# Recommendation tower: the spread of the next group behind the first ReLUs, its transposes behind layer 2

## The diff under test

ScalarE's spread of group g+1 stands in group g, behind the two first ReLUs of group g-1, and no longer behind the copy of z of group g-1. TensorE's first two parts of the transposes of group g+1 stand at the end of steps 3 and 4, behind layer 2 and the lookups of the step, and layer 2 of group g-1 stands in step 2 and no longer in step 3.

```diff
@@ -109,7 +109,7 @@
 
 LATE_FIRST = 22
 LATE_STEPS = 12
-LAYER1_AT, LAYER2_AT = (0, 1), 3
+LAYER1_AT, LAYER2_AT = (0, 1), 2
 Z_LOW_AT, H1_LOW_AT = 1, (2, 3)
 SPLIT_FROM = 2
 ROUND_AT = 2
@@ -465,7 +465,6 @@
             act.wait_ge(mlp_in, 16 * MLP_LOADS)
             spread_group(0, 0)
             copy_coef()
-            spread_group(1, 1)
             for g in range(GROUPS):
                 p = g % 2
                 for c in range(NC):
@@ -474,12 +473,12 @@
                             relu1(g - 1, i)
                     if g == SPLIT_FROM and c == ROUND_AT:
                         round_weights()
+                if g < GROUPS - 1:
+                    spread_group(g + 1, 1 - p)
                 if g > 0:
                     relu2(g - 1)
                     copy_y(g - 1)
                 copy_z(g, p)
-                if g < GROUPS - 2:
-                    spread_group(g + 2, p)
             for i in range(2):
                 relu1(GROUPS - 1, i)
             relu2(GROUPS - 1)
@@ -790,8 +789,6 @@
                     contract(g, p, c)
                     if c == 1:
                         transpose_values(g, 2)
-                    if g < GROUPS - 1 and c >= MC - 1:
-                        transpose_values(g + 1, c - (MC - 1))
                     for i in range(2):
                         if g > 0 and c == LAYER1_AT[i]:
                             layer1(g - 1, 1 - p, i)
@@ -799,6 +796,8 @@
                         layer2(g - 1)
                     for i in late_lookups(NC * g + c):
                         look_up(1, i)
+                    if g < GROUPS - 1 and c >= MC - 1:
+                        transpose_values(g + 1, c - (MC - 1))
                 if g > 0:
                     layer3(g - 1)
             m, p = GROUPS - 1, (GROUPS - 1) % 2
```

## The computation

```python
e = stack([tbl_s[ids[:, s]] for s in range(16)], axis=1)     # 2048 x 16 x 16
A = repeat(x0, 16, axis=1)                                   # x0: 2048 x 39 x 16
Bm = repeat(e, 39, axis=2).reshape(2048, 16 * 39, 16)
z = einsum('bnh,bnd,nk,khd,kd->bkh', A, Bm, alpha, w, hv)    # 2048 x 16 x 16
h = concatenate([z.reshape(2048, 256), dense_ctx], axis=1)
h = maximum(h @ W_top1 + b_top1, 0)                          # 512 wide
h = maximum(h @ W_top2 + b_top2, 0)                          # 256 wide
y = h @ W_top3                                               # 2048 x 1
```

## Where the time went without the edit

| | |
|---|---|
| median of 3 runs | 384.76 us |
| profiled execution | 384.27 us, span 382.5 us |
| TensorE matmul busy | 181.6 us (47%) |
| VectorE busy | 170.5 us (45%) |
| ScalarE busy | 81.1 us (21%) |
| GpSimd busy | 141.3 us (37%) |
| the 16-copy spread, mean of one copy | 330 ns |
| VectorE product, mean of one | 2281 ns |

### One profiled run, no edit

One profiled execution on the slowest core, in us unless ns is written; L12 is line 12 of the kernel. 1 busy time (PEld: TensorE's weight loads), 2 busy tenths in 40 slices (PEclk: granted clock), 3 DMA queues, 4 the chain that ended last, 5 costly groups with the idle time before them and its releaser, 6 DMA issues. The chain is left out here.

```text
span 382.5 us, 5619 instructions
## 1 busy us (share of the span) xinstructions
PE 181.6 (47%) x2426; PEld 137.7 (36%) x2426; DVE 170.5 (45%) x218; ACT 81.1 (21%) x219; POOL 141.3 (37%) x151
## 2 busy tenths in 40 slices
PE   1631100000000000000001998779998998988996
PEld 1621000000000000000000898556675776766775
DVE  4941000001000000000000787999998998988961
ACT  3277223000000000000000005304125425425222
POOL 3877777777777777777700000000000000000000
PEclk9965555555555555555555555668999999999999
DMA  8999994000000000000000000007272658658000
GB/s 261 250 228 237 231 284 130 7 6 7 6 7 7 7 7 7 6 7 7 6 1 0 2 3 3 2 2 159 64 161 63 136 115 191 137 126 182 2 0 3
DMA packets 12053, 29.23 MB, mean 76 GB/s; under 512 B 4317, under 2 KB 7261, under 8 KB 9981
## 3 DMA queue, kind: packets, MB, share of 16 engines
q1 hardware_dynamic: 5212, 20.22, 23.7%
q10 hardware_dynamic: 2160, 7.34, 6.6%
q0 software_dynamic: 4656, 1.32, 3.6%
HBM read 28.86 MB, written 0.01 MB: 75 GB/s over the span
## 5 line engine op out<-in xcount | busy, mean ns | idle before, releaser
L336 POOL DMA_INDIRECT e_all<-tbl,ids_sb x144 | 139.9, 971 | 48.2 <-issue 43.6
L659 PE MATMUL bank<-parts,onehot 125*128 125x48 bf16 x1024 | 54.9, 203 | 136.0 <-issue 122.3
L539 DVE TENSOR_SCALAR onehot<-ids_h,masks_sb 125x1024 bf16<-125x1024 f16 x128 | 54.2, 482 | 143.4 <-remote 141.9
L659 PEld LDWEIGHTS bank<-parts,onehot 125*128 125x128 bf16 x1024 | 47.4, 112 | 146.5 <-issue 128.1
L602 DVE TENSOR_TENSOR prod<-x_main,bank 128x2048 f32<-128x2048 f32 x32 | 72.5, 2281 | 0.8 <-PE bank L690 0.8
L427 ACT ACTIVATE spread<-e_all 128x128 f32<-128x128 f32 (+3 forms) x128 | 29.3, 330 | 170.6 <-DVE e_all L546 170.6
L700 PE MATMUL bank<-prod,coef 128*32 128x256 f32 x640 | 44.7, 400 | 7.5 <-DVE prod L602 7.5
L643 PE MATMUL bank<-prod,bsum_sb 128*32 128x32 f32 x128 | 9.1, 254 | 42.6 <-issue 42.6
L546 DVE TENSOR_REDUCE e_all<-bank 128x128 f32<-128x384 f32 x14 | 7.8, 554 | 46.1 <-remote 40.1
L700 PEld LDWEIGHTS bank<-prod,coef 128*32 128x32 f32 x640 | 17.4, 112 | 20.6 <-DVE prod L602 8.1
L707 PE MATMUL bank<-splits 128*128 128x256 f32 x96 | 24.2, 288 | 0.4 <-ACT splits L455 0.4
(11 more groups left out here) (52 smaller groups left out, 135.6 us busy)
## 6 DMA issues: line engine op xcount, KB each, us to landing
x_main<-x_m SPq DMA_DIRECT2D x16, 512.0 KB
x_last<-x_l SPq DMA_DIRECT2D x8, 1024.0 KB
prod<-ids_t ACTq DMA_DIRECT2D x14, 512.0 KB
e_all<-tbl,ids_sb POOLq DMA_INDIRECT x144
spread<-dense_t SPq DMA_DIRECT2D x8, 128.0 KB
prod<-small_tables SPq DMA_DIRECT2D x1, 512.0 KB, 4.9
w1z_sb<-w1z SPq DMA_DIRECT2D x1, 512.0 KB
w_sb<-w SPq DMA_DIRECT2D x1, 512.0 KB
```

The costliest lines, as they stand in the source:

```text
L336: pool.indirect_dma_start(out=e_all[:, t * E + s * D:t * E + (s + 1) * D], out_offset=None, in_=tables[s], in_offset=bass.IndirectOffsetOn ...
L539: dve.tensor_scalar(onehot[:, at % SLOTS, :], ids_h[:, n, a * HALF:(a + 1) * HALF], row_sb[:, i:i + 1], None, ALU.is_equal).then_inc(oneho ...
L659: last = pe.matmul(look_ps[turn % 2][:, t * PARTS * D:(t + 1) * PARTS * D], onehot[:, at % SLOTS, t * P:(t + 1) * P], parts[:, i, :, :].re ...
```

## Expected

No single engine bounds the kernel: a 14.20 us group has TensorE busy 13.20, VectorE 12.95. Groups 3 to 6 gain nothing net; of new waits in groups 0 to 2 and 7, 2 us last: 386.6 us, range 384.2 to 389.0.

## On the chip

Change in run time: +1.3%.

The changed kernel takes 390.55 us (median of 10 runs, 388.08 to 391.44), the kernel before 384.82 us beside it (10 runs, 382.94 to 388.43). The ratio is 1.0128, with a 95% interval of 1.009 to 1.0166: slower by 1.3%, and beyond the forecast range of 384.2 to 389.0 us.

A forecast was written before the change was run, and what follows sets the result against it.

The forecast's parts named there:

- the removed wait: Groups 3 to 6: VectorE's 1.13 us behind a late ReLU, then TensorE's 1.00 us, should vanish, at most about 4 us.
- it is spent again: Groups 3 to 6: new TensorE waits of about 0.4 and 0.6 us use up the gain in the same group.
- 13.2 us of work and about 1.0 us of new waits make about 14.2 us again: Groups 3 to 6: TensorE's work plus its new waits keep the group at about 14.2 us, against 14.20 before.
- a wait of 0.4 was forecast: Start of a group: TensorE waits about 0.4 us for VectorE's first product, ready 2.3 us after the transposes.
- forecast 0.6: TensorE waits 0.6 us for the subtraction of z, ready at about 5.2 us when TensorE comes at 4.6.
- part of this disappears in older waits: New waits of groups 0 to 2 and group 7 partly vanish in existing waits; 2 us last, 0.5%.
- waits of about 1 and 1.3 us: VectorE waits for the last lookup and four transposes: about 1 us in group 0, 1.3 us in group 1.
- about 1 us for group 7: Group 7 gets about 1 us of new waits and had none to lose.
- 2 us as lasting: Whole kernel: what remains of the new waits after part disappears in older ones, 2 us or 0.5%.

## Review

### Why the prediction was wrong

The direction was right (slower), the size was not: 386.6 us was forecast and 390.55 measured, against 384.82 before.

**The main cause of the outcome is TensorE's order.** The first transposes of the next group stand behind layer 2 and behind the lookups, and VectorE, which used to go into the next group without a pause, waits for them: 1.42 us ahead of group 1, 1.27 ahead of group 2 and 1.8 ahead of each of groups 4 to 7, 9.8 us in all in the profile. With TensorE's order changed alone the kernel took 389.23 us, with the same 14.65 us per group and the same length from the first spread to the end (154.8 us, changed kernel 154.9, before 148.5). Two further runs split the loss. With the transposes put back ahead of the lookups the kernel took 387.13 us: in its profile groups 0 to 2 fell from 59.59 us to 55.80 (before: 55.63), and groups 3 to 6 kept 58.63. With 0.96 us of layer 2 moved behind the transposes it took 387.53 us: groups 0 to 2 kept 59.56 us, and groups 3 to 6 fell from 58.62 us to 55.71 (before: 55.77).

**Right: the removed wait, and that it is spent again.** The prediction said that a wait of VectorE for a late ReLU would vanish and be replaced by new waits in the same group. VectorE's 1.13 us ahead of the low part of layer 1, behind ScalarE's spread, disappeared as forecast. The kernel before ran in a ring, a closed chain of items that each wait for the one before and come round once per group: copy of z, spread, first ReLU, low part, product, contraction, transposes, layer 2, layer 3, copy of z. Taking the spread out of it left room for another one: transposes, two products, low part of z, layer 1, contractions, layer 2, transposes.

**Wrong: "13.2 us of work and about 1.0 us of new waits make about 14.2 us again".** The new ring takes 14.65 us. In group 4 of the kernel before:

```profile
316.46 0.40 PE L772 MATMUL bank<-h_sb,w_sb 128*1 128x64 f32 x16
316.69 1.05 PE L700 MATMUL bank<-prod,coef 128*32 128x256 f32 x16
...
318.00 0.28 PE L707 MATMUL bank<-splits 128*128 128x256 f32 x1
...
318.96 0.64 PE L736 MATMUL bank<-splits 128*128 128x256 f32 x4
...
325.63 0.65 PE L690 MATMUL bank<-ident,spread 128*128 128x128 f32 x4
326.05 0.36 PE L707 MATMUL bank<-splits 128*128 128x256 f32 x1
```

and in the changed kernel:

```profile
315.13 0.66 PE L689 MATMUL bank<-ident,spread 128*128 128x128 f32 x4
315.72 1.07 PE L699 MATMUL bank<-prod,coef 128*32 128x256 f32 x16
...
317.30 0.40 PE L771 MATMUL bank<-h_sb,w_sb 128*1 128x64 f32 x16
318.22 1.07 PE L699 MATMUL bank<-prod,coef 128*32 128x256 f32 x16 [0.51 <-DVE prod L601]
...
319.56 0.28 PE L706 MATMUL bank<-splits 128*128 128x256 f32 x1
...
321.02 0.73 PE L735 MATMUL bank<-splits 128*128 128x256 f32 x4 [0.34 <-DVE splits L566]
```

Counted from start to start, TensorE needs 0.69 us more from layer 3 to the first contraction (0.92 against 0.23), where a wait of 0.4 was forecast, and 0.50 more from the high to the low part of layer 1 (1.46 against 0.96; forecast 0.6). The transposes, followed now by a contraction and not by layer 2, take 0.17 us more (0.59 against 0.42), which the forecast did not have. That is 1.36 us, and with items of 0.10 us and less about 1.5, for the 1.07 us (start to start) that were removed. Group 3 weighed more: in the kernel before it took only 13.14 us (299.94 to 313.08; changed kernel 14.66), mainly because VectorE's wait for the late ReLU was only 0.26 us there, which a period read in group 4 did not show. Over groups 3 to 6 the two make 58.62 us against 55.77, a loss of 2.85 us where none was forecast.

**Wrong: "part of this disappears in older waits".** For groups 0 to 2 the prediction found the right mechanism, transposes behind layer 2 and the lookups, and waits of about 1 and 1.3 us (measured 1.42 and 1.27). With about 1 us for group 7 it then counted only 2 us as lasting, as the rest would disappear in waits that were there before. Nothing disappeared, and more was added: 59.59 us against 55.63, 3.96 us lost. The older wait, of VectorE for the last lookups in group 2, was 1.33 us in the kernel before and 2.42 in the changed one. Since TensorE now reaches its transposes late, VectorE's one-hots come late too, and TensorE waits 1.84 us for them in group 2, where it had not waited before: each engine passes its lateness back to the other. TensorE's granted clock may have a part in it, which no run separates: its mean in this stretch was 0.88 in the changed kernel, and 0.91 both before and with the transposes put back.

**Also wrong, to the other side:** group 7 and the tail were forecast to lose about 1 us; from the first product of group 7 to the end it was 25.96 us against 26.79. Layer 2 of group 5 is done ahead of that product now, and part of the loss of the groups before is paid back there.

**ScalarE's half of the change costs nothing that these runs show beside TensorE's new order, but alone it costs most:** with it alone the kernel took 397.74 us, since the transposes then wait 2.34 us in each of groups 3 to 6 for a spread that starts only behind the second ReLU, and the clock falls behind that wait. So ScalarE's half needs TensorE's half, not the other way round, and the change as a whole replaces one ring by a longer one.

### What to carry to other kernels

When a wait is taken out of a periodic schedule, write down the ring that remains, item by item, and its length: if each engine does its list in order, moving one item behind another only chooses which ring is the longest. Take the ring's terms from start to start in the timeline rather than from busy times, and read the period in every group, not in one. Where two engines feed each other in turn, do not count on a wait of the one to absorb a delay put into the other: here it came back. Put what the other engine needs next (here the transposes) ahead of what nobody waits for yet.

### What the runs showed of the hardware

A short wait can cost more than its length through TensorE's clock. With ScalarE's order changed alone, TensorE stood 2.34 us for the spread; the granted clock then went from 1.00 to 0.50 (1.2 GHz in place of 2.4), and layer 2 took 4.46 us against 3.06. The clock was back at 1.00 from 354 us on, while TensorE, which had resumed at 349.88, worked without a pause. The same followed each of that kernel's four waits of 2.34 us, one in each of groups 3 to 6. The Trainium skill, "TensorE: Matmul & The Clock Gate", section "HAM oscillation — how this bites in real kernels", describes a matmul kernel that falls back to the lower clock in every round because TensorE waits for a DMA in every round. This trace agrees on the fall in every round, behind waits for ScalarE in place of a DMA.

The fall is not certain, though. In the changed kernel a wait of 1.84 us early in group 2 was followed by a clock of 0.50 from 283 to 286 us; with TensorE's order changed alone the same wait of 1.84 us left it at 1.00. That kernel had stood longer at 0.50 earlier, from 261 to 267 us, so that the mean clock up to group 3 came to 0.88 in both, and both lost about 4 us there (3.96 and 3.92). The clock is thus not ruled out as a part of that loss: the mean was 0.91 in the kernel before, and also in the one with the transposes put back ahead of the lookups, which lost 0.17 us there. As an estimate from these means, 0.88 of 59.59 us and 0.91 of 55.63 us, the changed kernel ran some 4 us longer at half the clock, which is at most about 2 us of TensorE's work.
